# The mixer's first projections, run between the products of the last feed-forward chunk

## What was changed

The two blocks become one. The function of the second is a class `Mixer` whose streams are called from the feed-forward's. In the feed-forward's first chunk they prepare the mixer's weights (`"weights", k` after unit k), in its last they make the first sequence's projections (`"ahead", k`). The last chunk's transposes back go to another bank (`turned`). The mixer's SBUF tiles are laid over those of attention and feed-forward that are free by then, and its PSUM tiles over the same eight banks. The decay rates' sign moves from VectorE to ScalarE, one gate's projection behind the first step, and the second sequence's transposes two steps later.

```diff
 class Gated:
...
+        def turned(i):
+            return py if isinstance(i, int) and i >= CHUNKS - 2 else pt
...
             def body(i, first, last):
                 for k in range(KC, 3 * KC):
...
                     if k == LATE and not last:
                         transposes(LN * (before(i + 1) + 1))
+                    if first:
+                        mixer.tensor(pe, ("weights", k))
+                    if last:
+                        mixer.tensor(pe, ("ahead", k))
...
             body(CHUNKS - 1, False, True)
+            mixer.tensor(pe, "spread")
             turn_back(CHUNKS - 1)
...
+class Mixer:
...
+        zones = {
+            "raw": [given.raw_at, given.raw_at + 22528], "attended": [given.at, given.at + 22528],
+            "sums": [over["a_acc"], gated.at["f_w12h"]], "layers": [over["a_xh"], over["a_xh"] + 36864],
...
+        pb = bank[:, 0:4, :].rearrange("p (s h) q -> p s (h q)", h=2)
+        py = bank[:, 4:6, :].rearrange("p h q -> p (h q)")
+        pr = bank[:, 6:8, :].rearrange("p h q -> p (h q)")
...
+        def sync(sp, part):
...
+            if part == "tokens":
+                sp.wait_ge(gated.wo_done, CHUNKS)
+                sp.wait_ge(gated.y_out, 16 * (HALVES + 1))
+                load(0)
+                return
+            if part == "rows":
+                rows_out(0)
+                sp.wait_ge(gated.z_done, CHUNKS)
+                for s in range(CS - 1):
+                    readout(s)
+                return
...
+        def gpsimd(pool, part):
...
+                if part == 0:
+                    pool.wait_ge(sel_in, 16)
+                pool.sem_inc(held, 1)
+                pool.tensor_scalar(sl[:, part * BANK:(part + 1) * BANK], sel_raw[:, part, :], 1.0, 1.0, ALU.mult, ALU.mult).then_inc(sel_ok, 1)
+                return
...
+        def scalar(act, part):
...
+            def decay_rates():
+                act.wait_ge(c_in, 48)
+                act.activation(av[:, :], av[:, :], ACT.Exp).then_inc(a_exp, 1)
+                act.wait_ge(a_exp, 1)
+                act.activation(av[:, :], av[:, :], ACT.Copy, scale=-1.0).then_inc(a_exp, 1)
+
+            if part == ("weights", 8):
+                convolution_hi()
+            elif part == ("weights", 10):
+                others_hi()
+            elif part == ("ahead", 4):
+                tokens_hi(0, 0)
+                tokens_hi(0, 1)
+            elif part == ("ahead", 6):
+                act.wait_ge(c_in, 48)
+                gated_input(0, 0)
+            elif part == ("ahead", 8):
+                gated_input(0, 1)
+            elif part == ("ahead", 10):
+                act.wait_ge(sel_ok, 4)
+                projected(0, 0)
+                projected(0, 1)
+            elif part == ("ahead", 11):
+                exp_table()
+                softplus(0, 0, 0)
+            if part != "main":
+                return
+            softplus(0, 0, 1)
+            softplus(0, 0, 2)
+            decay_rates()
+            for k in range(3):
+                softplus(0, 1, k)
+            act.wait_ge(a_exp, 2)
...
+        def tensor(pe, part):
...
+            if part == ("weights", 8):
+                tf.pe_sums(pe, bank[:, 7, 0:2])
+            elif part == ("ahead", 4):
+                pe.wait_ge(tf.q_dve, 3)
+                transposes(0, 0)
+                transposes(0, 1)
+            elif part == ("ahead", 5):
+                pe.wait_ge(w_lo, 2)
+                convolve(0, 0, 0)
+            elif part == ("ahead", 6):
+                convolve(0, 0, 1)
+            elif part == ("ahead", 7):
+                convolve(0, 1, 0)
+                convolve(0, 1, 1)
+            elif part == ("ahead", 9):
+                pe.wait_ge(c_in, 48)
+                double(0, 0)
+                double(0, 1)
+            elif part == ("ahead", 11):
+                pe.wait_ge(w_lo, 3)
+                widen(0, 0)
+            elif part == "spread":
+                widen(0, 1)
+                pe.wait_ge(sel_ok, 4)
+                spread_b(0)
+                spread_b(1)
+            if part != "main":
+                return
+            project_z(0, 0)
+            pe.wait_ge(set_ok, 4)
+            pe.wait_ge(gated.chain, gated.residuals_done)
...
+        def vector(dve, part):
...
+            if part == ("weights", 5):
+                tf.dve_sums(dve)
+            elif part == ("weights", 7):
+                mixed_taps()
+            elif part == ("weights", 9):
+                tf.dve_quantise(dve, bank[:, 7, 0:2])
+            elif part == ("weights", 10):
+                convolution_lo()
+            elif part == ("weights", 11):
+                others_lo()
+            elif part == ("ahead", 4):
...
+                tokens_lo(0, 0)
+                tokens_lo(0, 1)
+            elif part == ("ahead", 6):
...
+                    dve.tensor_scalar(dg[:, c, :], idf[:, :], cv[:, c, CD:CD + 1], None, ALU.mult).then_inc(set_ok, 1)
+            elif part == ("ahead", 10):
+                projected_lo(0, 0)
+                projected_lo(0, 1)
+            if part != "main":
+                return
             softplus(0, 0)
```

More of the change, by code:

```diff
@@ L8 @@
+import math
 from contextlib import ExitStack
@@ L819, in load_second, with sync @@
             sp.dma_start(xt[:, :, :], x_tok[1]).then_inc(given.xt_in, 16)
-        def sync(sp):
+        def sync(sp, mixer):
             with sp.Fori(0, CHUNKS - 2) as i:
@@ L829, in sync @@
                 sp.dma_start(y_d[i], y2[:, :, :]).then_inc(y_out, 16)
+            mixer.sync(sp, "tokens")
             for i in (CHUNKS - 2, CHUNKS - 1):
@@ L832, in sync, with gpsimd @@
                 sp.dma_start(y_d[i], y2[:, :, :]).then_inc(y_out, 16)
+                if i == CHUNKS - 2:
+                    mixer.sync(sp, "rows")
             sp.wait_ge(y_out, 16 * (CHUNKS + 1))
-        def gpsimd(pool, part):
+        def gpsimd(pool, part, mixer=None):
             def power(at):
@@ L869, in body @@
                     split(i, k)
+                    if first:
+                        mixer.gpsimd(pool, k - 2 * KC)
                 if not last:
@@ L883, in gpsimd @@
                 return
+            mixer.gpsimd(pool, "constants")
             for k in range(KC):
@@ L890, in gpsimd, with scalar @@
             power(LN * after(CHUNKS - 1) + 4)
-        def scalar(act, part):
+        def scalar(act, part, mixer=None):
             def weights_hi(k):
@@ L914, in unscaled, with body @@
                 act.activation(zs[:, :, :], pz[:, :, :], ACT.Copy, scale=s3c[:, 0:1]).then_inc(zs_ok, 1)
-            def body(i, last):
+            def body(i, first, last):
                 for k in range(KC, 3 * KC):
@@ L924, in body @@
                         tokens_hi(i + 1)
+                    if first:
+                        mixer.scalar(act, ("weights", k))
+                    if last:
+                        mixer.scalar(act, ("ahead", k))
                 if not last:
@@ L937, in scalar, with tensor @@
             gates(0)
-            body(0, False)
+            body(0, True, False)
             with act.Fori(1, CHUNKS - 1) as i:
-                body(i, False)
-            body(CHUNKS - 1, True)
-        def tensor(pe, part):
+                body(i, False, False)
+            body(CHUNKS - 1, False, True)
+        def tensor(pe, part, mixer=None):
             def project(n):
@@ L1042, in tensor, with vector @@
             body(CHUNKS - 1, False, True)
+            mixer.tensor(pe, "spread")
             turn_back(CHUNKS - 1)
-        def vector(dve, part):
+        def vector(dve, part, mixer=None):
             def weights_lo(k):
@@ L1087, in residual @@
                 dve.wait_ge(x1_ok, i + 1)
-                dve.tensor_tensor(r2[:, :, :], pt[:, :, :], x1[:, :, :], ALU.add).then_inc(chain, 1)
+                dve.tensor_tensor(r2[:, :, :], turned(i)[:, :, :], x1[:, :, :], ALU.add).then_inc(chain, 1)
                 moments(r2, LN * after(i) + 1)
@@ L1118, in body, with beside @@
             def body(i, first, last):
+                def beside(k):
+                    if first:
+                        mixer.vector(dve, ("weights", k))
+                    if last:
+                        mixer.vector(dve, ("ahead", k))
                 split(i, KC)
@@ L1409, in dve_normed, with __init__, apart, apart_no @@
         m.then_inc(self.y_last, 1)
-def mixer_and_ternary(nc, y_d, w_proj, taps, conv, w_x, w_dt, a_log, w_out, sel, ident, z_d, w1, w2, b1, b2, out):
-    NB = 2
-    NS = 16
-    STEPS = NB * NS
-    TOTAL = BATCH * STEPS
-    NT = CTX // P
-    HALVES = CTX // BANK
-    KW = 4
-    PAD = KW
-    CB, CD, CT = KW, KW + 1, KW + 2
-    FIRST, SECOND = (22, 24, 26, 28), (1, 3, 5, 7)
-    ROWS = slice(2 * 16, 3 * 16)
-    INPUT_ROWS = slice(8, 8 + 16)
-    XT, PA, PB, HS, HC, CS = 3, 3, 2, 3, 3, 4
-    APART = (10, 16)
-    def apart(s):
-        return s % STEPS in APART
-    def apart_no(s):
-        return sum(apart(i) for i in range(s))
```

(264 more changed lines are left out.)

1239 lines of the change are left out of this document (598 added, 641 removed).

## The computation

```python
def _layernorm(x, axis=-1, eps=1e-05):
    m = jnp.mean(x, axis=axis, keepdims=True)
    v = jnp.var(x, axis=axis, keepdims=True)
    return (x - m) / jnp.sqrt(v + eps)
...
        h = jax.nn.silu(_tlin(x, w1_w, w1_s)) * _tlin(x, w2_w, w2_s)
        h = jax.nn.gelu(_tlin(h, h1_w, h1_s), approximate=False)
        h = jax.nn.gelu(_tlin(h, h2_w, h2_s), approximate=False)
        return _tlin(h, w3_w, w3_s)
...
            xz = x @ in_proj_w.T
            x_inner, z = jnp.split(xz, 2, axis=-1)
            x_c = jax.lax.conv_general_dilated(x_inner.transpose(0, 2, 1), conv_w, ...)
            x_conv = _silu((x_c + conv_b[None, :, None]).transpose(0, 2, 1))
            x_dbl = x_conv @ x_proj_w.T
            dt_lr = x_dbl[..., :dt_rank]
            B_ssm = x_dbl[..., dt_rank:dt_rank + d_state]
            C_ssm = x_dbl[..., dt_rank + d_state:]
            dt = jax.nn.softplus(dt_lr @ dt_proj_w.T + dt_proj_b)
            A = -jnp.exp(A_log)
            dA = jnp.exp(jnp.einsum('bld,dn->bldn', dt, A))
            dBx = jnp.einsum('bld,bln->bldn', dt * x_conv, B_ssm)

            def step(h, inp):
                a_t, bx_t, c_t = inp
                h = a_t * h + bx_t
                y_t = jnp.einsum('bdn,bn->bd', h, c_t)
                return (h, y_t)
...
            y = ys.transpose(1, 0, 2) + x_conv * D_param
            return y * _silu(z) @ out_proj_w.T
...
    x = L0_attn_x
    x = _layernorm(x + _L0_attn_ref(x, ...), axis=-1)
    x = _layernorm(x + _L0_ffn_ref(x, ...), axis=-1)
    x = _layernorm(x + _L1_attn_ref(x, ...), axis=-1)
    x = _layernorm(x + _L1_ffn_ref(x, ...), axis=-1)
```

## Where the time went without the edit

| what | value |
|---|---|
| median of 3 runs | 2001.61 us (1999.41 to 2005.07) |
| profiled execution, its span | 2001.59 us, 1999.8 us |
| busy: TensorE, VectorE, GpSimd, ScalarE | 1853.2, 1344.7, 1293.4, 942.2 us |
| TensorE busy in 1300 to 1400 us | 97.28 us, granted clock 1.00 |
| TensorE busy in 1400 to 1450 us | 27.15 us, granted clock 0.80 |
| TensorE busy in 1450 to 1470 us | 8.28 us, granted clock 0.66 |
| VectorE busy in 1400 to 1450, 1450 to 1470 us | 17.83, 10.05 us |
| VectorE busy in 1580 to 1600 us | 19.90 us |

### One profiled run, no edit

How to read it: one execution, slowest core, us unless ns; L and a number is a source line. 1 busy time by engine, 2 the same in 40 slices (tenths; PEclk the granted TensorE clock), 3 DMA queues, 4 the chain that set the end, 5 groups by cost and what they waited for, 6 DMA issues and landing times. The chain is left out here.

```text
span 1999.8 us, 31810 instructions
## 1 busy us (share of the span) xinstructions
PE 1853.2 (93%) x10722; PEld 1118.7 (56%) x10722; DVE 1344.7 (67%) x1676; ACT 942.2 (47%) x1172; POOL 1293.4 (65%) x839
## 2 busy tenths in 40 slices
PE   7999999999999999999998999999569798888787
PEld 4555555555555555555555788787334354544346
DVE  5666666666656666666665344444379999999998
ACT  4454545454545545454545222332365756465434
POOL 5677777777777776868675222322147888878854
PEclk9999999999999999999998999999779999999999
DMA  2301010101010101010111112110234454444531
GB/s 99 124 27 53 26 52 26 52 26 52 31 47 31 47 31 47 31 47 31 47 64 64 48 59 99 53 52 10 93 118 160 152 174 150 143 165 166 180 105 64
DMA packets 50423, 152.65 MB, mean 76 GB/s; under 512 B 6466, under 2 KB 7234, under 8 KB 48964
## 3 DMA queue, kind: packets, MB, share of 16 engines
q1 hardware_dynamic: 50372, 152.01, 21.9%
HBM read 128.39 MB, written 23.59 MB: 76 GB/s over the span
## 5 line engine op out<-in xcount | busy, mean ns | idle before, releaser
L369 POOL TENSOR_TENSOR a_acc<-a_acc,a_e 128x1024 f32<-128x1024 f32 x254 | 500.6, 1971 | 18.0 <-ACT a_e L438 1.3
L438 ACT ACTIVATE a_e<-a_bank 128x1024 f32<-128x1024 f32 (+3 forms) x384 | 339.0, 918 | 365.1 <-PE a_bank L509 183.3
L1695 POOL TENSOR_TENSOR m_hc<-m_hs,m_cs 128x1024 f32<-128x1024 f32 x128 | 301.4, 2369 | 120.2 <-DVE m_hs L2109 69.2
L576 PE MATMUL a_bank<-a_e,a_v 128*64 128x512 f32 (+3 forms) x1536 | 331.1, 552 | 0.4 <-ACT a_e L438 0.4
L369 POOL TENSOR_TENSOR a_acc<-a_e 128x1024 f32<-128x1024 f32 x64 | 153.4, 2397 | 250.2 <-ACT a_e L438 250.2
L656 DVE TENSOR_REDUCE a_part<-a_bank 128x2 f32<-128x1024 f32 (+3 forms) x256 | 249.8, 1017 | 63.7 <-PE a_bank L530 53.1
L2109 DVE TENSOR_TENSOR_SCAN m_hs<-m_pa,m_pb 128x1024 f32<-128x1024 f32 x120 | 274.2, 2285 | 9.2 <-issue 3.6
L656 DVE TENSOR_REDUCE a_nmc<-a_bank 128x2 f32<-128x1024 f32 x128 | 156.5, 1223 | 142.0 <-PE a_bank L530 142.0
L1963 PE MATMUL m_py<-m_hc,m_idf 128*128 128x512 f32 x512 | 244.8, 603 | 0.0
L1732 ACT ACTIVATE m_pa<-m_dt,m_av 128x1024 f32<-128x1024 f32 x120 | 134.9, 1143 | 99.3 <-DVE m_hs L2109 99.1
L849 POOL TENSOR_SCALAR f_ah<-f_act 128x512 fp32r<-128x512 f32 x96 | 67.9, 707 | 164.9 <-ACT f_act L921 141.7
(11 more groups left out here) (223 smaller groups left out, 3352.6 us busy)
## 6 DMA issues: line engine op xcount, KB each, us to landing
m_cs<-readout_rows SPq DMA_DIRECT2D x128, 512.0 KB, 3.8
a_xb<-in_xT SPq DMA_DIRECT2D x32, 512.0 KB, 4.1
attended<-a_ots SPq DMA_DIRECT2D x64, 256.0 KB, 2.0
f_ot<-attended SPq DMA_DIRECT2D x8, 2048.0 KB, 7.8
a_w<-in_wpk SPq DMA_DIRECT2D x32, 257.0 KB, 2.7
m_ex<-input_rows SPq DMA_DIRECT2D x8, 512.0 KB, 4.8
a_e<-in_xT SPq DMA_DIRECT2D x4, 512.0 KB, 7.8
f_xt<-in_x_tok SPq DMA_DIRECT2D x8, 256.0 KB, 7.5
```

The lines of the kernel that those rows point to most:

```text
L369: pool.tensor_tensor(acc[:, c, :, lo:BANK], before[:, :, lo:BANK], e[:, slot, :, lo:BANK], ALU.add).then_inc(add_done, 1)
L438: act.activation(e[:, slot, :, lo:BANK], ps[:, at, :, lo:BANK], ACT.Exp).then_inc(s_free, 1)
L576: m = pe.matmul(po[h * DK:(h + 1) * DK, lo:BANK], v[:, slot, j, h * DK:(h + 1) * DK], e[:, exp_no(0, c, j) % ESLOTS, h, lo:BANK], start=(j ...
L1695: pool.tensor_tensor(hc[:, s % HC, :], hs[:, s % HS, :], cs[:, s % CS, :], ALU.mult).then_inc(hc_done, 1)
```

## Expected

The prediction took a serial chain, not an engine, as the limit where the change acts: first scan some 26 us earlier, less 2 us for chunk 0, net gain 24 us, so 1977.5 us, range 1968 to 1988.

## Timing with the edit

The edit saved 1.4% of the run time.

The changed kernel took 1974.34 us (median of 4 runs, 1972.10 to 1977.92), the kernel before 2000.51 us beside it. The ratio is 0.9858, interval 0.9844 to 0.9872. The forecast was 1977.5 us, from 1968 to 1988. The profiled execution has a span of 1970.3 us against 1999.8 us.

The account below looks back on a forecast made before the run.

Parts of the forecast that it names:

- 26 us, less 2 us for the preparation of weights in chunk 0: Mixer's first scan near 1440 instead of 1466.05 us, some 26 us earlier; 2 us off for weight preparation delaying TensorE's splits.
- the 24 us: Whole kernel: the forecast net gain, 24 us, giving 1977.5 us.
- The sum of the last chunk: TensorE, last feed-forward chunk: adds convolutions 11.2 us, small products 3.62, transposes about 1.2, less the 2.4 us gap filled.
- second-layer units ending near 1418 us: TensorE, last feed-forward chunk: with the added mixer work its units end near 1418 us, against 1403.65 before.
- Softplus to first scan: Mixer start: from VectorE's first softplus step to the first scan stays serial at 8.65 us.
- The 1 us allowed for table loads: ScalarE, last feed-forward chunk: 1 us allowed for table loads between Gelu and Silu.
- from the units' end to the normalisation's: End of last chunk: 9.9 us becomes some 13 us, with the widening's second half and first input rows put in between.
- the forecast (2): Chunk 0: 2 us lost as VectorE and ScalarE get weight preparation between the splits that TensorE waits for.
- what the first scan gains reaches the end whole: Mixer from the first scan on: VectorE sets the pace with a scan and a product per step, so the gain stays whole.
- The way to a slower time: Mixer's 128 steps: reused buffers or banks add 0.25 us waits each, 32 us, about 2009 us; slower by over 0.3%: chance 0.04.

## Afterwards

### Why the prediction was right, and where its sum was thin

**The main cause of the gain: the first scan of the mixer starts 24.2 us earlier (1441.86 instead of 1466.05 us), because its preparation no longer stands alone on the chain between the feed-forward's end and softplus.** The forecast had named this: 26 us, less 2 us for the preparation of weights in chunk 0. The kernel went from 2000.51 to 1974.34 us, ratio 0.9858 (0.9844 to 0.9872).

**What the 24 us are made of, which the forecast did not separate.** From the eviction of the sixth chunk's result to the first scan it was 127.77 us before and is 100.95 us now, 26.8 us less.

- One block instead of two, with all the loads and preparation still behind the last chunk: 128.19 us, and a ratio of 0.9987 to the kernel before. The barrier by itself was worth nothing: VectorE waited 8.83 us for the same load of the taps.
- With the weights loaded and prepared by the end of chunk 0 and the tokens loaded early, but the projections behind the last normalisation: 117.00 us, 11.2 us less, at a ratio of 0.9947.
- With the tokens' split also ahead of the normalisation: 111.74 us, 5.3 us less, at 0.9913.
- With the projections between the units, as changed: another 10.8 us less.

The last step works both ways. The convolutions lie in the 2.40 us in which the second layer waits for VectorE, and units lie in the waits for Silu and for the split. With the projections behind the units and only the tokens' split ahead of the normalisation, TensorE's waits of 1.25, 2.63, 1.30 and 2.00 us stood open on the way to softplus, and the 2.40 us again: 9.6 us. In the changed kernel the new gaps come to 2.4 us. Besides, seven matmuls behind the 2.40 us and seven behind the 2.63 us started 0.43 us apart or more instead of 0.23, some 3 us. The 7.2 us of waits and these 3 us are most of the 10.8. The lower clock behind the 2.40 us, 1.5 us of it, did not show behind the same gap with the projections behind the normalisation, so the last two steps may be 6.8 and 9.3 us as well.

**The sum of the last chunk held.** The forecast had its second-layer units ending near 1418 us; they ended at 1421.3, of which 2.6 us are the later start of the chunk, for which the forecast took 2 us off separately. Softplus to first scan was forecast at 8.65 us and took 8.64 us (1433.22 to 1441.86). Two errors cancel here. The 1 us allowed for table loads was thin as all that the chunk would wait: up to the units' end TensorE waited 1.5 us, 0.50 for ScalarE's Silu and 1.04 for VectorE's split of the tokens, for which the forecast had no term. But from the units' end to the normalisation's it was 12.0 us instead of 13, although a third wait of 0.88 us lies there.

ScalarE switches between Gelu and Silu twice in the chunk. Its timeline in the changed kernel:

```profile
1408.78 0.69 ACT L280 ACTIVATE f_act<-a_bank,f_sc 128x512 f32<-128x512 f32 x1 [6.78 <-PE a_bank L333]
1409.48 1.28 ACT L1160 ACT_TABLE_LOAD   x1
1410.78 1.11 ACT L1160 ACTIVATE m_xc<-a_bank,m_cv 128x1024 f32<-128x1024 f32 x1
1411.91 1.28 ACT L280 ACT_TABLE_LOAD   x1
1413.21 0.69 ACT L280 ACTIVATE f_act<-a_bank,f_sc 128x512 f32<-128x512 f32 x1
```

From the end of a Gelu (1409.47) to the start of Silu it is 1.31 us, and a second load follows before the next Gelu. The Trainium skill (ScalarE: Activation LUTs, What ACT_TABLE_LOAD costs) puts 1283 ns on the load and 1380 ns more on a drain at each switch. The load agrees with the 1.28 us here; the drain does not show, and the measurement decides.

**Chunk 0 cost 2.5 us, near the forecast (2).** From the start of its second layer to ScalarE's eviction of its result it is 23.2 us instead of 20.7, and two waits are 2.2 us of that. VectorE makes the mixer's weights, the ternary ones among them, between two splits, and the next chunk's first units wait. TensorE's timeline of the changed kernel:

```profile
1133.05 0.50 PE L331 MATMUL a_bank<-f_x1h,f_w12h 128*128 128x512 f32 x1 [1.64 <-DVE f_x1l L467]
...
1137.37 0.50 PE L331 MATMUL a_bank<-f_x1h,f_w12h 128*128 128x512 f32 x1 [0.56 <-DVE f_act L481]
```

**A term was missing.** The forecast said that what the first scan gains reaches the end whole. It did, and more came on top: 5.3 us in the profiled executions (533.75 us from first scan to end before, 528.44 now), and some 2 us by the medians (26.2 less 24.2), as the profiled execution of the changed kernel is the fastest of its four. The diff also moves a gate's projection behind the first step's input rows, and the second sequence's transposes two steps later. The forecast left that out. By the twentieth scan this accounts for 3.8 us: that scan comes 68.89 us after the first in the changed kernel, 72.73 us before, and 72.70 us with these two moves alone put back, where the third scan comes 10.62 us after the first rather than 6.89. In two other runs with the new order the lead at that scan was 2.1 us, so it is worth 2 to 4 us there. The time with the two moves put back (1975.61 us, ratio 0.9869) lies within the noise of the changed kernel's.

Another 1.5 us come between the 100th and the 103rd scan, and they go with the granted clock rather than with the change. From 365 to 380 us after the first scan it was 0.89 before and 1.00 in the changed kernel. In the run with the tokens' split ahead of the normalisation, whose code is the changed kernel's there, it was 0.89 too, and these 1.5 us were missing. All six profiles go that way, three at each clock; each is one execution.

**The way to a slower time did not come.** It was that a reused buffer or bank would make each of the 128 steps wait. A scan still takes 2285 ns, and VectorE idles 9.5 us in all ahead of its scans, against 9.2 us before.

### What to carry to other kernels

Two serial chains of different stages can be worth more woven into each other than one after the other, even where TensorE looks full: here each filled the other's waits for the other engines. But cut such a gain into its parts before naming it. Here, added in this order, the removed barrier gave none of 27 us, the early loads and weights 11, the order on the engines at the join 5 and the weaving 11.

### What the runs showed of the hardware

How much the granted clock of TensorE took from the unwoven version. The first window is of the changed kernel, over its last chunk, the second of the run with the projections behind the normalisation, over the stretch that holds them; columns: window, its length, busy us of PE, PEld, DVE, ACT, POOL, granted clock, DMA share, GB/s.

```profile
1381.00:1430.00 49.00, 45.18 (x192) 33.66 (x191) 13.11 (x35) 24.47 (x29) 6.54 (x10) 1.00 0.08 25
```

```profile
1405.00:1455.00 50.00, 32.48 (x111) 22.25 (x109) 11.05 (x28) 18.08 (x23) 2.53 (x4) 0.86 0.17 57
```

Woven, the granted clock is 1.00 throughout, the 2.4 GHz level. Behind the normalisation it falls to a mean of 0.86. After TensorE had idled 5.20 us, nine matmuls in a row started 0.43 us apart, the 1.2 GHz level, before they came 0.23 us apart again. So a wait was paid for a second time: nine matmuls at 0.2 us more are 1.8 us. The Trainium skill (TensorE: Matmul & The Clock Gate, What's actually happening) says that the throttled clock is the default and that activity releases it; these rows agree.

Such a wait does not cost the same each time. Behind the 2.40 us gap between the layers of chunk 0 the matmuls of the changed kernel started 0.23 us apart at once. In the profiles of two other kernels with the same code there, the first seven started 0.36 us apart or more, and the granted clock from 1115 to 1130 us was 0.89 instead of 1.00. From the end of the gap to ScalarE's eviction of the chunk it took 24.6 us in those, and 23.2 us in the changed kernel. I had not expected identical code to differ so between executions.
